# Placing the units of a graph step singly between score tiles, and reordering the loads of the first batch

### Which function is being tuned?

```python
# layer 1, x [8, 1024, 256], adj [8, 1024, 1024], 8 heads of 32
q, k, v = x @ Wq + bq, x @ Wk + bk, x @ Wv + bv      # split into heads
scores = einsum('bnhd,bmhd->bhnm', q, k) / sqrt(32)
attn = softmax(where(adj == 0, -inf, scores))
x = layernorm(einsum('bhnm,bmhd->bnhd', attn, v) @ Wo + bo + x) * gamma + beta
# layer 2, for labels 1..4 of adj (these inputs hold label 1 alone)
weight = (adj == label) / (sum((adj == label), -1) + 1e-8)
agg = einsum('dbmn,bnh->bmdh', weight, x)
out = relu(agg @ Wd.T + bd)
r = sigmoid(out @ Wri.T + bri + x @ Wrh.T + brh)
z = sigmoid(out @ Wzi.T + bzi + x @ Wzh.T + bzh)
n = tanh(out @ Wni.T + bni + r * (x @ Wnh.T + bnh))
x = layernorm((1 - z) * n + z * x) * gamma + beta
```

### Which lines change?

In the preparation of batch 0 the projections of group 0 are made in the order keys, queries, and all eight come ahead of the values; they use stage buffers of their own. The moves of group 0 start with the keys, then 256 query columns, then the others; the first tile waits for the keys and these columns alone. Wv is loaded behind the first constants, after two adjacency tiles, and the layer-2 weights behind nearly all adjacency tiles. Projections and values stand singly between the first tiles; the masks of the edges follow after every four tiles or so.

In the steps, the neighbour sums, the products of the gates and the activations are split into single units placed between single tiles in a new order on TensorE, ScalarE and VectorE; the blend of old and new state is three units instead of one. The first two bias tiles of the next batch are made at the end of part A.

```diff
+BIAS_AHEAD = 2
+FIRST_PARTS = [(0, 1, 0), (0, 1, 1), (0, 0, 0), (0, 0, 1), (1, 0, 0), (1, 0, 1), (1, 1, 0), (1, 1, 1)]
+FIRST_QUERIES = 2 * P
...
             def sync_program(sp):
+                def first_loads():
+                    move_part(0, 1)
+                    move_part(0, 0, slice(0, FIRST_QUERIES), "stack_first")
+                    move_part(0, 0, slice(FIRST_QUERIES, N))
+                    load_adj(0, 2)
+                    move_part(1, 0, slice(0, HALF))
+                    move_part(1, 0, slice(HALF, N))
+                    move_part(1, 1)
+                    load_adj(0, 3)
+                    load_adjT(0, 0)
+                    load_adj(0, 4)
+                    load_setup()
...
+                    load_adj(0, 7)
+                    load_late()
...
             def tensor_program(pe):
+                def first_tiles():
+                    for i in range(4):
+                        project(0, i)
+                    score_tiles(1)
+                    for i in range(4, 8):
+                        project(0, i)
+                        score_tiles(1)
+                    pe.wait_ge(s["wv_in"], 16)
+                    for i in range(4):
+                        values(0, i)
+                        score_tiles(1)
+                    score_tiles(27)
...
                 def phase_b(b, update, prepare):
-                    for dh in range(DC):
-                        neighbours(0, dh, 0, 0, first=True)
-                    score_tiles(2)
...
+                    neighbours(0, 1, 0, 0)
+                    score_tiles(2)
+                    neighbours(0, 1, 1, 0)
+                    neighbours(0, 0, 0, 0)
+                    score_tiles(1)
+                    neighbours(0, 0, 1, 0)
+                    score_tiles(1)
...
+                    dense(0, 1)
+                    score_tiles(2)
+                    hidden(0)
+                    reset_out(0)
+                    new_out(0)
+                    score_tiles(1)
+                    update_x(0)
+                    update_out(0)
+                    score_tiles(2)
...
             def vector_program(dve):
                 def phase_a(b, more_to_come):
...
+                            if more_to_come and q >= QUARTERS * NT - 2 * BIAS_AHEAD and q % 2 == 1:
+                                make_bias((q - QUARTERS * NT) // 2 + BIAS_AHEAD)
...
                 def phase_b(b, update, prepare):
-                    reset(0)
-                    edges(1)
-                    score_tiles(1)
-                    join(0)
-                    score_tiles(2)
-                    edges(2)
-                    score_tiles(2)
-                    combine(0)
...
+                    edges(1)
+                    score_tiles(1)
+                    reset(0)
+                    join(0)
+                    edges(2)
+                    score_tiles(3)
+                    difference(0)
+                    gated(0)
+                    score_tiles(2)
+                    combine(0)
```

More of the change, by code:

```diff
@@ L279, in programs @@
             past = {} if general else raised(b + 1, max(0, b))
+            parts = [(i // 4, i // 2 % 2, i % 2) for i in range(8)] if update else FIRST_PARTS
+            to_hi, to_lo = (stage_hi, stage_lo) if update else (first_hi, first_lo)
             def up(name, n):
@@ new lines, in first_loads @@
+                def first_loads():
[10 more added lines that the diff above has]
+                    load_setup()
+                    load_adjT(0, 1)
+                    load_adj(0, 5)
+                    for i in range(2, 4):
+                        load_adjT(0, i)
+                    load_adj(0, 6)
+                    for i in range(4, 6):
+                        load_adjT(0, i)
+                    load_adj(0, 7)
+                    load_late()
+                    for i in range(6, NT):
+                        load_adjT(0, i)
+                    sp.wait_ge(s["setup_made"], 6)
+                    for i in range(3):
+                        sp.dma_start(bo_rows[i:i + 1, :], bo_parts[:, i, :]).then_inc(s["bo_in"], 16)
@@ L385, in phase_b @@
                     if not update:
[L386 to L408, removed]
+                        first_loads()
+                    else:
+                        for i in range(2, 4):
+                            load_adj(n, i)
+                        load_adjT(n, 0)
+                        for i in range(4, 7):
+                            load_adj(n, i)
+                        for i in range(1, 4):
+                            load_adjT(n, i)
+                        load_adj(n, 7)
+                        for i in range(4, NT):
+                            load_adjT(n, i)
                     for g in range(G):
@@ L637, in phase_a, with turn_x1, neighbours @@
                         others(q)
-                def turn_x1(mh):
-                    for dh in range(DC):
[L642 to L646, removed]
+                def turn_x1(mh, dh):
+                    if not update:
+                        return
+                    if general:
+                        pe.wait_ge(s["recip_made"], up("recip_made", 2 * labels))
+                    elif mh == 0:
+                        pe.wait_ge(s["normed"], up("normed", NT))
+                        if prepare:
+                            pe.wait_ge(s["vals_sb"], up("vals_sb", 4))
+                    if mh == 1:
+                        pe.wait_ge(s["s_made"], up("s_made", 2))
+                    for t in range(4):
+                        last = pe.transpose(GB[2 * mh + dh][:, t * P:(t + 1) * P], x1[:, 4 * mh + t, dh * P:(dh + 1) * P], ident[:, :])
+                    last.then_inc(s["x1T_ps"], 1)
+                def neighbours(mh, dh, e, x):
                     if not attend:
                         return
+                    first, last = (e, x) == (0, 0), (e, x) == (1, 2)
+                    if first and mh == 0:
+                        pe.wait_ge(s["y_sum"], up("y_sum", 4))
+                    if first and mh == 1:
+                        pe.wait_ge(s["agg_sb"], up("agg_sb", dh + 1))
+                    if mh == 0 and x == 0:
+                        pe.wait_ge(s["normed"], up("normed", 4 * (e + 1)))
+                    if mh == 0 and x == 1:
+                        pe.wait_ge(s["rest_made"], up("rest_made", e + 1))
+                    if mh == 0 and x == 2:
+                        pe.wait_ge(s["x1c_made"], up("x1c_made", e + 1))
                     for k in range(4):
@@ L655, in neighbours, with dense @@
                         mm.then_inc(s["agg_ps"], 1)
+                def dense(mh, oh):
+                    if not attend:
+                        return
+                    if mh == 0:
+                        pe.wait_ge(s["agg_sb"], up("agg_sb", 3 + oh))
+                    else:
+                        pe.wait_ge(s["x1T_sb"], up("x1T_sb", 3 + oh))
+                    for c in range(DC):
+                        last = pe.matmul(GB[2 + oh][:, :], wd[:, c, oh * P:(oh + 1) * P],
+                                         aggT[mh][:, c, :], start=(c == 0), stop=(c == DC - 1))
+                    last.then_inc(s["wd_ps"], 1)
@@ new lines, in products, with reset_x @@
+                def products(q, bank, w, v, first, last):
+                    o = slice(q % 2 * P, (q % 2 + 1) * P)
+                    for c in range(DC):
+                        mm = pe.matmul(GB[bank][:, :], w1[w][:, c, o], v[:, c, :], start=(first and c == 0),
+                                       stop=(last and c == DC - 1))
+                    return mm
+                def reset_x(q):
+                    if update:
+                        mh = q // 2
+                        pe.wait_ge(s["x1T_sb"], up("x1T_sb", 2 * (mh + 1)))
+                        if mh == 1:
+                            pe.wait_ge(s["out_sb"], up("out_sb", 3))
+                        if q > 0:
+                            pe.wait_ge(s["rt_made"], up("rt_made", q))
+                        if attend and not before and q == 0:
+                            pe.wait_ge(s["late_in"], 16 * N_LATE)
+                        products(q, R_BANK[mh], "rh", x1Ts[mh], True, False)
@@ new lines, in new_out @@
+                def new_out(q):
+                    if update:
+                        mh = q // 2
+                        pe.wait_ge(s["out_sb"], up("out_sb", 2 * (mh + 1)))
+                        if q > 0:
+                            pe.wait_ge(s["s_made"], up("s_made", q))
+                        if q == 2:
+                            pe.wait_ge(s["fin_normed"], up("fin_normed", 4 * (before + 1)))
+                        products(q, NI_BANK[mh], "ni", outT, True, True).then_inc(s["ni_ps"], 1)
@@ new lines, in update_x, with update_out @@
+                def update_x(q):
+                    if update:
+                        pe.wait_ge(s["x1T_sb"], up("x1T_sb", 2 * (q // 2 + 1)))
+                        if q > 0:
```

(158 more changed lines are left out.)

435 lines of the change are left out of this document (182 added, 253 removed).

### Where does the old version spend its time?

The page is one execution under the profiler, slowest core; times in us unless marked ns, Lnnn a source line. Parts: engine busy times, 40 slices in busy tenths (PEclk is TensorE's granted clock), DMA queues, the critical chain, the costliest instruction groups (busy, mean ns, idle before and its releaser), DMA issues. The chain is left out here.

```text
span 2002.7 us, 21809 instructions
## 1 busy us (share of the span) xinstructions
PE 1781.3 (89%) x7373; PEld 834.2 (42%) x7373; DVE 1642.5 (82%) x2442; ACT 1361.8 (68%) x2005; POOL 234.2 (12%) x174
## 2 busy tenths in 40 slices
PE   5579998899988999889998999989998899988995
PEld 3233354334543354433543345433544335443342
DVE  3688988898878988889887988789888898879923
ACT  2587758766777758777587766877587765877611
POOL 0000020120210120120201202012101202012012
PEclk8557999999999999999999999989999999999997
DMA  6322342134312343124420344223431244201000
GB/s 181 106 92 80 90 127 95 41 94 98 128 53 82 92 106 110 37 86 94 127 90 17 108 94 126 73 81 79 101 121 43 71 105 121 95 22 49 16 22 22
DMA packets 70644, 169.03 MB, mean 84 GB/s; under 512 B 14129, under 2 KB 26482, under 8 KB 70514
## 3 DMA queue, kind: packets, MB, share of 16 engines
q1 hardware_dynamic: 66050, 150.83, 26.2%
q0 software_dynamic: 4480, 16.78, 2.2%
HBM read 99.89 MB, written 17.33 MB: 59 GB/s over the span
## 5 line engine op out<-in xcount | busy, mean ns | idle before, releaser
L911 ACT ACTIVATE scores<-scores,negmax 128x1024 f32<-128x1024 f32 x512 | 586.0, 1145 | 258.5 <-DVE negmax L1186 257.3
L1186 DVE CUSTOM_DVE_ANT_0 scores<-SP,bias 128x1024 f32<-128x1024 f32 x512 | 615.6, 1221 | 141.1 <-PE SP L463 102.7
L1147 DVE TENSOR_TENSOR ground<-ground,edge 128x1024 f32<-128x1024 f32 x512 | 621.2, 1266 | 46.2 <-ACT ground L889 45.3
L889 ACT ACTIVATE ground<-SP 128x1024 f32<-128x1024 f32 x512 | 496.8, 1026 | 209.8 <-PE SP L564 205.4
L463 PE MATMUL SP<-kst,qst 96*128 96x512 f32 x1024 | 443.8, 528 | 105.1 <-DVE negmax L1186 92.7
L564 PE MATMUL SP<-qst,kst 97*128 97x512 f32 x1024 | 369.7, 468 | 13.0 <-ACT ground L889 12.1
L463 PEld LDWEIGHTS SP<-kst,qst 96*128 96x128 f32 x1024 | 192.3, 206 | 307.7 <-DVE negmax L1186 193.2
L587 PE MATMUL GB<-ground,vals 128*32 128x512 f32 x2048 | 281.5, 623 | 15.7 <-DVE ground L1147 15.0
L564 PEld LDWEIGHTS SP<-qst,kst 97*128 97x128 f32 x1024 | 173.2, 197 | 251.3 <-ACT ground L889 200.6
L1406 POOL TENSOR_SCALAR small<-mv 128x4 f32<-128x4 f32 x16 | 9.7, 606 | 911.1 <-DVE mv L1087 911.1
L1428 POOL TENSOR_SCALAR small<-mv 128x4 f32<-128x4 f32 x16 | 4.1, 259 | 788.9 <-DVE mv L1126 788.9
(11 more groups left out here) (125 smaller groups left out, 1862.8 us busy)
## 6 DMA issues: line engine op xcount, KB each, us to landing
adj_n<-in_adj SPq DMA_DIRECT2D x64, 512.0 KB, 3.9
kst<-adj_t SPq DMA_DIRECT2D x128, 128.0 KB, 2.4
turned<-in_adjT SPq DMA_DIRECT2D x32, 512.0 KB, 3.8
qst<-scores SPq DMA_DIRECT2D x96, 128.0 KB, 2.4
xT<-in_xT SPq DMA_DIRECT2D x8, 1024.0 KB, 8.1
kst<-x1c SPq DMA_DIRECT2D x64, 128.0 KB, 2.4
qst<-final SPq DMA_DIRECT2D x128, 64.0 KB, 2.0
adj_t<-in_adjT SPq DMA_DIRECT2D x16, 512.0 KB, 4.5
```

What stands on the lines that cost most here:

```text
L889: act.activation(probs[q % PSLOTS][:, 2 * hp:2 * hp + 2, :], SP[p % 2][:, :].rearrange("p (h n) -> p h n", h=2), ACT.Exp).then_inc(s["prob ...
L911: act.activation(scores[u % SLOTS][:, :], scores[u % SLOTS][:, :], ACT.Exp, scale=-1.0, bias=negmax[:, h, t:t + 1], accum_out=rowsum[:, h, ...
L1147: dve.tensor_tensor(tile, tile, bc(edge[:, t, j % NH * HALF:(j % NH + 1) * HALF], [P, 2, HALF]), ALU.min).then_inc(s["prob_masked"], 1)
L1186: dve.tensor_tensor_reduce(out=scores[u % SLOTS][:, :], in0=SP[ring(u) % 2][:, :], in1=bias[t % BIAS_SLOTS][:, :], scale=-1.0, scalar=-NEG ...
```

### What were the times without the change?

| what | value |
|---|---|
| median of three runs | 2004.66 us (2004.6 to 2005.19) |
| time of the profiled execution, its span | 2004.37 us, 2002.7 us |
| busy: TensorE, VectorE, ScalarE | 1781.3, 1642.5, 1361.8 us |
| first matmul of the kernel; first score tile; first tile of part A | 12.40; 37.57; 162.25 us |
| mean granted clock of TensorE, 80 to 160 us; 440 to 460 us | 0.50; 1.00 |
| busy, 440 to 460 us (part A): TensorE, VectorE, ScalarE | 19.96, 18.50, 15.36 us of 20 |
| one score tile on VectorE; on ScalarE | 1.22; 1.15 us |
| one bias tile on VectorE | 0.68 us |
| one DMA issue of a stack move | about 0.63 us |

### Did it help?

The changed kernel takes 1942.72 us (median of four runs, 1939.41 to 1945.0); the kernel before took 2004.63 us in the same comparison.

A forecast was written before the change was run, and what follows sets the result against it. The prediction took VectorE and TensorE, neither full, to wait for each other in the score stretches. From 2004.7 us it took 7 for the first batch and 13 for three steps, giving 1984.7, predicted as 1985 us, range 1966 to 1999.

The forecast's parts named there:

- three such steps give 13 us: Score stretches inside steps, beside edge sums and gates: three steps, about 4.5 us recovered in each, 13 us together.
- 4.5 us a step: Score stretch of a step: single units between single tiles recover about 4.5 of TensorE's some 15 us idle time.
- the four rows: Profile rows from 540 to 620 us in the steps: VectorE busy for 63.6 of 80 us, TensorE for 70.6.
- Come off VectorE here: Two bias tiles of 0.68 us, moved into the attention stretch, cost nothing there and leave VectorE's score stretch.
- The first batch: Score stretch before 162 us: 4 to 5 us from earlier moves, 2 to 3 from edge masks, together 7 us.
- the moves end at 66 to 67 us: First batch, sync queue: 72 issues at about 0.63 us each from 20.3 us, landing at 69 to 71 us.
- TensorE's 14.0 us wait: First batch before the change: TensorE, out of first-group tiles at 60.6 us, waits for the second head group's moves.
- An even spread of the edge masks: First batch: spreading the edge masks evenly may give 2 to 3 us more.
- The last step: The step without score tiles: worth nothing either way.
- The strongest way to slower: Three steps: a tile stands behind a late-input gate unit, 5 us more each, about 2013 us; slower had chance 0.10.

### Why was the prediction right in direction and too small?

**The main cause.** Of the 61.9 us, 59.5 come from the new order of the steps together with the two bias tiles made ahead: with every step in its former order and only the first batch changed, the kernel took 2002.2 us, against 1942.72 us for the change and 2004.63 us before it. Seven steps carry score tiles, and each got shorter, by 9.2 us on average and from 235.5 to 225.4 us in the last ones. VectorE's busy time in such a step hardly changed (203.5 to 202.9 us) and TensorE's fell by 3.1 (217.7 to 214.6); most of the gain is idle time between score tiles.

**The count of steps was wrong.** The prediction took its gain per step times three ("three such steps give 13 us"). Eight batches give seven steps with score tiles and a last one without. This was a plain miscount, and the trace had the answer, since the row-sum transpose that heads a step appears eight times. With seven, the prediction's own 4.5 us a step would have been 31.5 us and its sum 1966 us, the low edge of its range.

**The gain per step was mis-sized by a factor of two.** It was set at 4.5 us, a third of TensorE's idle time. Measured were 9.2 us on average over the seven, 6.8 in the first and 10.0 to 10.1 in the last three. By score tiles the gain in the sixth step is 2.9 us up to the 29th tile, 4.1 from there to the 45th (the middle stretch below), and 2.5 behind it. I had read TensorE's gaps alone. VectorE's gaps were 1.7 times as large, 25.7 us against 15.1 in the 140.7 us of the sixth step's second part. After the change they are 15.8 and 8.3 us of 131.2, so the order closed 9.8 us of VectorE's and 6.8 of TensorE's (2.5 of the 9.8 are an operation of the next part and a lengthened bias tile, and not work that filled a gap). That both engines were short of full and waiting for each other was right; both gaps can be closed at once, and TensorE's matmuls got 2.7 us cheaper there as well (125.6 to 122.9 us busy). Some of that is clock: the granted clock of the middle stretch was 0.96 before and 1.00 after, and in the first step, where it was 1.00 in both, this stretch gained 2.4 us (37.7 to 35.3) and not 4.1. Two figures of the working are slightly off: VectorE's busy time over the four rows adds up to 63.5 us and not 63.6, and three times 4.5 is 13.5.

**The bias tiles were underrated.** "Come off VectorE here" was right but got no term of its own. With just the two tiles made at the head of the score stretch again, the kernel took 1956.29 us, 13.6 more. The first stretch of the step's second part grew by 1.63 us, as much as VectorE's busy time in it (1.62), though VectorE idles for 6.5 us there. Only one of the two bias tiles falls into it, and this tile took 1.61 us and not 0.69: it started while GpSimd was in an operation on another tile and ended 0.55 us behind it. So the price is that of a tile at a bad place more than that of two tiles. With the neighbour sums in their former order, where no bias tile lasted over 0.74 us in that stretch, making the two tiles ahead was worth 0.5 us (53.8 against 54.4). That they cost nothing in the attention stretch, the step's first part, was about right: in the second to seventh steps it lasts 94.6 to 94.8 us before and 94.2 to 95.6 after.

**The first batch gave 3 us, not 7.** The forecast that the moves end at 66 to 67 us and that group 1 lands at 69 to 71 us was about right (TensorE went on with it at 67.98). The reading of TensorE's 14.0 us wait from 60.6 to 74.6 us as a wait for group 1 was wrong, and so 74.6 us was no landing of its moves (the last was issued at 68.34). The first-group tiles had not run out; VectorE waited 13.24 us for the third adjacency tile, whose load was issued at 68.98 us behind all the stack moves. The change put this load before them, so the ninth tile came 9.7 us sooner. By the end 2.9 us of it were left. Between the 17th and the 49th tile 32 tiles take 60.0 instead of 49.9 us. An even spread of the edge masks had been counted as a gain of 2 to 3 us; in the stretch that now holds seven of them and the set-up (six before), VectorE is idle for 12.4 us where it was for 5.6. No run isolates the masks, the set-up or the order of the loads in this, and whether another spread would have kept the lead was not tried.

**The last step was not neutral.** It was said to be worth nothing either way. It got slower: from its row-sum transpose to the end it took 193.2 us and takes 198.9. The new order is the cause: with the former order put back in all steps this stretch took 193.0 us again, with it in the sums alone 195.7 and in the gates alone 196.2. There are no tiles to fill gaps there. TensorE's second wait inside the sums grew from 1.26 to 2.12 us and the one before the closing transpose from 2.30 to 3.51, which is 2.1 of the 5.7 us.

**What was tried for the middle stretch and fell.** The largest single wait there was 2.77 us of TensorE for the copies of the turned state, with the dense product behind it at 3.66 us instead of 1.98. With these copies no longer in a row on ScalarE in the former order, the wait was 0.50 us and the middle stretch 2.3 us shorter in the sixth step (37.1 against 39.4), but the last stretch took 0.8 us more, in three steps the attention stretch took 1.4 to 3.6 us more at a lower granted clock, and the kernel took 2006.14 us, no better than 2005.15 us before. Removing the wait alone is worth nothing in the whole. Putting the copies back in a row into the changed kernel gave 1942.85 us, the same as the change; but TensorE waited only 0.43 us there, so that kernel says nothing about the wait. At an equal clock of 1.00, in the first step, the middle stretch takes 37.7 us with the wait, 37.1 without it, and 35.3 with the whole new order. Nor does either half of the new order give the gain: with the sums in the former order the kernel took 1986.71 us, with the gates in it 1991.13 us. A step takes 235.5 us with neither half new, 232.3 with either, 225.4 with both. That is shown; which pairs of units make the remaining 3.7 us or so (10.1 less twice 3.2) was not isolated, and a part of it may be the joints of those two kernels.

**The strongest way to slower did not come.** It was that a tile would stand behind a gate unit whose input comes late. In the last stretch, that of most gates, TensorE's idle time fell instead, from 8.2 to 5.7 us in the sixth step.

### What carries over to other kernels?

Count how often a stretch is run, from a mark in the trace, before multiplying a gain by it: the miscount alone took 18 us off the forecast gain. When several in-order engines alternate between two streams, size a new order from the idle time of every engine in the stretch, and test it whole, because here two halves of an order were worth 3 us a step each and 10 together, while the removal of the longest wait of the middle stretch alone was worth nothing. Before pricing a unit that is to be moved, look at how long each single one lasts in the trace: a bias tile of 0.69 us took 1.61 us at one place, and the place cost more than the work. The changed kernel still has such a tile: the last bias tile of a step takes 1.94 us, where it took 0.68 before, in all seven steps. What it would give to move it was not tried.

### What did the runs show of the hardware?

Where a bias tile on VectorE met a GpSimd operation, one of the two lasted longer, and which one went by which started first. A bias tile that started inside a GpSimd operation took 1.61 us at one place and 1.94 us at another, each time ending 0.55 us past that operation's end, and it takes 0.68 to 0.69 us where none meets it. Where the bias tile of the kernel before started first, 0.16 us ahead, it took 0.68 us and GpSimd's operation 2.74 us; where GpSimd's same operation started first in the changed kernel it took 2.37. These are readings of traces, in which GpSimd's times are rough; no run moved GpSimd's operations.

```profile
1480.40 2.37 POOL L1603 TENSOR_TENSOR final<-final,row_g 128x1024 f32<-128x1024 f32 x1 [2.76 <-DVE final L1243]
1481.38 1.94 DVE L1292 TENSOR_SCALAR bias<-adj_n 128x1024 bf16<-128x1024 int32 x1
```

The same pair in the kernel before:

```profile
1537.35 0.68 DVE L1179 TENSOR_SCALAR bias<-adj_n 128x1024 bf16<-128x1024 int32 x1
1537.51 2.74 POOL L1416 TENSOR_TENSOR final<-final,row_g 128x1024 f32<-128x1024 f32 x1 [2.75 <-DVE final L1097]
```

The granted clock took back a saving. With the copies of the turned state no longer in a row on ScalarE and the steps otherwise in the former order, the middle stretch ran at clock 1.00 in every step, where the former order shows 0.96 from the second step on, yet in three of the seven steps the attention stretch ran at 0.93 to 0.94 instead of 0.96 and took 96.1 to 98.4 us for 94.8 us. The profiled executions show no more than this sequence, and why the clock fell in those steps stays open.

A dense product of four matmuls took 1.98 us behind a wait of 0.77 us, at a granted clock of 1.00, and 3.66 us behind a wait of 2.77 us, at 0.50 (580.93 to 584.30 us in the kernel before). These are the two levels, 2.4 and 1.2 GHz. The Trainium skill, page "TensorE: Matmul & The Clock Gate", section "Part 1: The HAM clock gate", says that the array's clock is gated down to half unless recent activity releases it. By that rule a shorter wait should leave the product at full clock, and the trace agrees: 1.99 us behind a wait of 0.50 us. The wait alone does not settle it: behind the same 2.77 us it took 1.98 us in the first step of the kernel before, and in five of seven steps with the gates in their former order.
